# A decoder block with a mixture of experts: what stands between its attention stage and its expert stage

### Which function is being tuned?

```python
x = x + attention(layernorm(x))            # 16 tiles
x = x + wkv(w, u, layernorm(x), ctx)       # 16 tiles
n = layernorm(x)
scores = einsum('btd,ed->bte', n, Wg)      # 8 experts
topk_s, topk_i = top_k(scores, 2)
probs = softmax(topk_s)
for e in range(8):
    h = silu(n @ W1[e].T) * (n @ W2[e].T)  # 352 hidden
    y = y + w[..., e:e+1] * (h @ W3[e].T)
x = x + y
```

### What does the change do?

Expert 0 is filled up a second time, after tile 14: a second count on TensorE (`count_picks(B - 1)`) and a second `fill_up` on VectorE raise its run to 512 rows (`fuller`), so that its fourth slot, the first main one, is complete without tile 15. The row numbers of that slot are loaded by themselves (`main_rows`), and GpSimd issues the first gather before tile 15's entries. The second main slot is either expert 0's or, if that has one main slot only, expert 1's: both columns are loaded without reading a register, and VectorE chooses by the count (`second_id`). The load of expert 1's last weight half waits for the first gather, and its pieces are split after the second slot's rows are taken. `first_id` stands ahead of `slot_table`, and the third early slot's scatter behind the third gather. Left out of the diff below are the new buffers and constant, the `short_ok` count in two waits, and the new arguments of the calls for the first fill.

```diff
@@ -197,10 +199,12 @@
                         work(i - stage)
                 body(i, at)
 
-        def slots(eng, body):
+        def slots(eng, body, between=None):
 
             n = eng.value_load(nslot[0:1, 0:1], min_val=E - 3, max_val=NS - 4) + (EARLY + 3)
             body(EARLY + 1, True, False, False)
+            if between:
+                between()
             body(EARLY + 2, True, True, True)
             with eng.Fori(EARLY + 3, n) as k:
                 body(k, True, True, True)
@@ -286,8 +290,8 @@
                 g = pick_of[e]
                 if e == 0:
                     pool.wait_ge(s["table_in"], 16)
-                if e == 11:
-                    pool.wait_ge(s["first_in"], 16)
+                if e == 11 or e == B - 1:
+                    pool.wait_ge(s["first_in"], 16 if e == 11 else 32)
                 pool.wait_ge(s["dest_ok"], g + 1)
                 pool.wait_ge(s["wt_ok"], 2 * g + 2)
                 for k in range(2):
@@ -341,9 +345,9 @@
                 nc.gpsimd.indirect_dma_start(xn[:], None, x3_dram, bass.IndirectOffsetOnAxis(ap=idg[:, 0:1], axis=0)).then_inc(s["m_xg"], 16)
 
             def first_gather():
-                pool.wait_ge(s["x3_out"], 16 * B)
+                pool.wait_ge(s["x3_out"], 16 * (B - 1))
                 pool.wait_ge(s["m_idg"], 1)
-                pool.wait_ge(s["m_xT"], 1)
+                pool.wait_ge(s["m_xT"], 3)
                 gather()
 
             def second_gather():
@@ -406,12 +410,12 @@
             scatter_early(0)
             enter(13)
             enter(14)
+            first_gather()
             enter(15)
             scatter_early(1)
-            first_gather()
-            scatter_early(2)
             second_gather()
             third_gather()
+            scatter_early(2)
             pool.wait_ge(s["x2_out"], 16 * 11)
             pool.wait_ge(s["x2_late"], 16 * (B - 11))
             pool.wait_ge(s["spare_out"], 32)
@@ -474,20 +478,22 @@
                 sp.wait_ge(s["entry_out"], 32 * 11)
                 sp.dma_start(first[:], slot_rows[:, 0:EARLY]).then_inc(s["first_in"], 16)
 
+            def main_rows():
+                sp.wait_ge(s["entry_out"], 32 * (B - 1))
+                sp.wait_ge(s["zero_ok"], 1)
+                sp.dma_start(tokens[:, 0:1, :], slot_rows[:, EARLY:EARLY + 1, :]).then_inc(s["first_in"], 16)
+
             def slot_rows_in(e):
 
                 if e == 0:
                     sp.wait_ge(s["entry_out"], 32 * B)
-                    sp.wait_ge(s["zero_ok"], 1)
-                    a = 0
+                    sp.dma_start(tokens[:, 1:B - EARLY, :], slot_rows[:, EARLY + 1:B, :]).then_inc(s["tokens_in"], 16)
+                    sp.dma_start(other_row[:], slot_rows[:, B:B + 1, :]).then_inc(s["tokens_in"], 16)
                 else:
                     sp.wait_ge(s["begins_ok"], 1)
-                    sp.wait_ge(s["tokens_in"], 16 * e)
+                    sp.wait_ge(s["tokens_in"], 16 * (e + 1))
                     a = sp.value_load(begins[0:1, e:e + 1], min_val=1, max_val=NS - 1)
-                n = B - EARLY if e < 1 else B
-                c = 16 * e + B - n
-                into = tokens[:, 0:n, :] if e == 0 else tokens[:, bass.ds(a, n), :]
-                sp.dma_start(into, slot_rows[:, c:c + n, :]).then_inc(s["tokens_in"], 16)
+                    sp.dma_start(tokens[:, bass.ds(a, B), :], slot_rows[:, 16 * e:16 * e + B, :]).then_inc(s["tokens_in"], 16)
 
             def ctx_in(c):
                 wait_prev(sp, s["qv_ok"], c)
@@ -530,9 +536,12 @@
             x2_to_out(15)
             x3_to_rows(15)
             load_second(0)
+            main_rows()
             slot_rows_in(0)
+            slot_rows_in(1)
+            sp.wait_ge(s["m_xg"], 16)
             load_second(1)
-            for e in range(1, E):
+            for e in range(2, E):
                 slot_rows_in(e)
             for e in range(2, E):
                 for half in range(2):
@@ -687,9 +696,11 @@
                 n = b - a
                 pe.wait_ge(s["picked_ok"], g + 1)
                 pe.wait_ge(s["run_ok"], b)
+                if a == B - 1:
+                    pe.wait_ge(s["raise_ok"], 2)
                 wait_prev(pe, s["sc_ok"], len(gated))
                 wait_prev(pe, s["place_ok"], g)
-                wait_prev(pe, s["short_ok"], len(counted))
+                wait_prev(pe, s["short_ok"], 2 * len(counted))
                 pe.matmul(att[:, 2, E:E + n * E], at["tri"], picked[:, 0:n, :].rearrange("p b e -> p (b e)"), start=True, stop=False)
                 pe.matmul(att[:, 2, E:E + n * E], at["ones"], before[:, g % 2, 0:n, :].rearrange("p b e -> p (b e)"),
                           start=False, stop=True).then_inc(s["rk_ps"], 1)
@@ -749,8 +760,8 @@
                 at(0, proj_v)
             schedule(body, B)
 
-            def count_picks():
-                pe.wait_ge(s["run_ok"], 12)
+            def count_picks(tiles):
+                pe.wait_ge(s["run_ok"], tiles + 1)
                 pe.wait_ge(s["pt_ok"], 4 * B - 1)
                 pe.wait_ge(s["sc_ok"], len(gated))
                 pe.wait_ge(s["place_ok"], len(ranked))
@@ -887,6 +898,7 @@
             gate(14)
             turn_y(15)
             rank(5)
+            count_picks(B - 1)
             early_down(1)
             turn_x3(15)
             gate(15)
@@ -1181,16 +1193,18 @@
             odds(6)
             early_weigh(1)
             early_hhi(2)
+            moe(EARLY, True, False, False)
             split_hi(1, 0)
             split_hi(1, 1)
+            moe(EARLY + 1, False, True, False)
             early_weigh(2)
-            moe(EARLY, True, False, False)
-            split_hi(1, 2)
-            split_hi(1, 3)
-            moe(EARLY + 1, False, True, False)
             act.wait_ge(s["tab_set"], 1)
 
-            slots(act, moe)
+            def last_pieces():
+                split_hi(1, 2)
+                split_hi(1, 3)
+
+            slots(act, moe, last_pieces)
 
         @block.vector
         def _(dve):
@@ -1251,8 +1265,8 @@
             def count(g):
                 a, b = picks[g]
                 dve.wait_ge(s["picked_ok"], g + 1)
-                if a == 11:
-                    dve.wait_ge(s["raise_ok"], 1)
+                if a >= 11 and g % 2 == 0:
+                    dve.wait_ge(s["raise_ok"], 1 if a == 11 else 2)
                 for e in range(a, b):
                     dve.wait_ge(s["run_ok"], e + 1)
                     later = before[:, g % 2, e - a + 1, :] if e + 1 < b else before[:, (g + 1) % 2, 0, :]
@@ -1533,13 +1547,13 @@
                 at(3, gaps)
             schedule(body, B + 1)
 
-            def fill_up():
-
-                dve.wait_ge(s["cnt_ps"], 1)
-                v.tensor_tensor(short[:], at["full"], att[:, 2, 48:48 + E], ALU.subtract).then_inc(s["short_ok"], 1)
-                dve.wait_ge(s["short_ok"], 1)
+            def fill_up(r, goal):
+
+                dve.wait_ge(s["cnt_ps"], r + 1)
+                v.tensor_tensor(short[:], at[goal], att[:, 2, 48:48 + E], ALU.subtract).then_inc(s["short_ok"], 1)
+                dve.wait_ge(s["short_ok"], 2 * r + 1)
                 v.tensor_scalar(short[:], short[:], 0.0, 1.0 / P, ALU.max, ALU.mult).then_inc(s["short_ok"], 1)
-                dve.wait_ge(s["short_ok"], 2)
+                dve.wait_ge(s["short_ok"], 2 * r + 2)
                 v.tensor_tensor(before[:, 0, 0, :], before[:, 0, 0, :], short[:], ALU.add).then_inc(s["raise_ok"], 1)
 
             def early_ids():
@@ -1575,7 +1589,7 @@
                 then(v.tensor_reduce(es, sc, AX_X, ALU.add))
 
             def first_id():
-                dve.wait_ge(s["tokens_in"], 16)
+                dve.wait_ge(s["first_in"], 32)
                 v.tensor_copy(idg[:, 0:1], tokens[:, 0, 0:1]).then_inc(s["m_idg"], 1)
 
             def slot_table():
@@ -1604,11 +1618,14 @@
                 v.memset(hold[:], 0.0).then_inc(s["tab_set"], 1)
 
             def second_id():
+
                 dve.wait_ge(s["tokens_in"], 32)
-                v.tensor_copy(idg[:, 1:2], tokens[:, 1, 0:1]).then_inc(s["m_idg"], 1)
+                then(v.tensor_tensor(choice[:, 0:1], other_row[:, 0, 0:1], tokens[:, 1, 0:1], ALU.subtract))
+                then(v.scalar_tensor_tensor(out=choice[:, 1:2], in0=cnt[:, 0:1], scalar=1.5, in1=choice[:, 0:1], op0=ALU.is_lt, op1=ALU.mult))
+                v.tensor_tensor(idg[:, 1:2], tokens[:, 1, 0:1], choice[:, 1:2], ALU.add).then_inc(s["m_idg"], 1)
 
             def third_id():
-                dve.wait_ge(s["tokens_in"], 48)
+                dve.wait_ge(s["tokens_in"], 64)
                 v.tensor_copy(idg[:, 2:3], tokens[:, 2, 0:1]).then_inc(s["m_idg"], 1)
 
             def low_x(k):
@@ -1728,18 +1746,20 @@
             weigh_group(6)
             place_group(6)
             slots_per_expert()
+            first_id()
             slot_table()
-            first_id()
-            rest_of(dve, 1, 0)
             low_x(EARLY)
             second_id()
```

(22 more changed lines are left out.)

### What did one profiled run look like?

One profiled execution on the slowest core, in us unless ns is written; L12 is line 12 of the kernel. 1 busy time (PEld: TensorE's weight loads), 2 busy tenths in 40 slices (PEclk: granted clock), 3 DMA queues, 4 the chain that ended last, 5 costly groups with the idle time before them and its releaser, 6 DMA issues.

```text
span 652.8 us, 15278 instructions
## 1 busy us (share of the span) xinstructions
PE 594.6 (91%) x4551; PEld 504.2 (77%) x4552; DVE 452.8 (69%) x948; ACT 375.2 (57%) x858; POOL 285.7 (44%) x274
## 2 busy tenths in 40 slices
PE   3999999999999999999979973999999999999990
PEld 2777787788887787888857542899999999999980
DVE  4666899998999989989999984253535454435330
ACT  4666788877888778877788862241514332424210
POOL 1222133322334333335664563274756574738331
PEclk9999999999999999999989986999999999999995
DMA  8700110111111121111144145565656584744422
GB/s 320 293 2 1 33 66 35 49 50 65 42 58 50 50 92 76 50 50 66 35 134 131 49 117 140 193 151 141 149 148 147 139 217 75 211 87 80 80 49 32
DMA packets 26767, 64.50 MB, mean 99 GB/s; under 512 B 5328, under 2 KB 5328, under 8 KB 24656
## 3 DMA queue, kind: packets, MB, share of 16 engines
q1 hardware_dynamic: 17328, 44.19, 19.5%
q0 software_dynamic: 9392, 19.70, 16.2%
HBM read 45.24 MB, written 18.78 MB: 98 GB/s over the span
## 4 chain that ended last, share of the span: by engine, by line
PE 85%; DVE 4%; issue 3%; DMA 3%; ACT 2%; POOL 1%; SPq 0%; ACTq 0%; POOLq 0%; DVEq 0%
PE qk_ps L548 12%; PE qk_ps L550 11%; PE qk_ps L549 11%; PE t L554 7%; PE att L635 5%; PE vp L548 4%; PE vp L550 4%; PE vp L549 4%; PE att L549 4%; PE att L548 3%; PE att L550 3%; PE att L640 3%; PE att L627 3%; PE qk_ps L554 2%; PE att L646 2%
## 5 line engine op out<-in xcount | busy, mean ns | idle before, releaser
L548 PE MATMUL qk_ps<-wbig,xnT_hi 128*128 (+2 forms) x400 | 146.3, 366 | 11.1 <-issue 4.8
L550 PE MATMUL qk_ps<-wbig,xnT_lo 128*128 (+2 forms) x400 | 139.6, 349 | 0.0
L549 PE MATMUL qk_ps<-wbig,xnT_hi 128*128 (+2 forms) x400 | 139.6, 349 | 0.0
L548 PEld LDWEIGHTS qk_ps<-wbig,xnT_hi 128*128 128x128 f32 x400 | 76.4, 191 | 18.6 <-issue 14.6
L550 PEld LDWEIGHTS qk_ps<-wbig,xnT_lo 128*128 128x128 f32 x400 | 76.2, 190 | 5.8
L549 PEld LDWEIGHTS qk_ps<-wbig,xnT_hi 128*128 128x128 f32 x400 | 76.5, 191 | 4.1
L262 POOL TENSOR_TENSOR yT<-num,rden 128x512 f32<-128x512 f32 x16 | 21.2, 1322 | 125.0 <-issue 111.0
L919 ACT ACTIVATE scratch<-att,nb 128x128 f32<-128x128 f32 x256 | 73.4, 393 | 2.1 <-DVE nb L1310 1.9
L1124 ACT ACTIVATE kA<-qk_ps 128x352 f32<-128x352 f32 x34 | 15.8, 464 | 89.5 <-PE qk_ps L550 89.5
L1633 DVE TENSOR_TENSOR qT<-qk_ps,kA 128x352 f32<-128x352 f32 x34 | 17.8, 525 | 68.2 <-ACT kA L1124 68.2
L924 ACT ACTIVATE scratch<-att 128x512 f32<-128x512 f32 x64 | 38.1, 595 | 31.7 <-PE att L635 31.0
(11 more groups left out here) (201 smaller groups left out, 1499.1 us busy)
## 6 DMA issues: line engine op xcount, KB each, us to landing
wraw<-w_moe SPq DMA_DIRECT2D x16, 1088.0 KB, 5.2
vT<-ctxT SPq DMA_DIRECT2D x16, 256.0 KB, 2.6
ctx_rows<-ctx SPq DMA_DIRECT2D x16, 256.0 KB, 3.1
y_out<-xres SPq DMA_DIRECT2D x16, 256.0 KB, 2.1
x3n_rows<-x3n SPq DMA_DIRECT2D x16, 256.0 KB, 2.0
xres<-x SPq DMA_DIRECT2D x2, 1536.0 KB, 13.9
scratch<-w_qkv SPq DMA_DIRECT2D x4, 512.0 KB, 7.5
scratch<-w_qkv SPq DMA_DIRECT2D x1, 1024.0 KB, 10.6
```

The costliest lines, as they stand in the source:

```text
L548: pe.matmul(dst, hi[:, k, :], w_hi, start=first, stop=False)
L549: pe.matmul(dst, hi[:, k, :], w_lo, start=False, stop=False)
L550: return pe.matmul(dst, lo[:, k, :], w_hi, start=False, stop=last)
```

### How fast was the old version?

| | |
|---|---|
| median of 3 runs | 657.46 us (654.84 to 658.86) |
| profiled execution: its time, its span | 654.49 us, 652.8 us |
| PE busy | 594.6 us (91%) |
| DVE busy | 452.8 us (69%) |
| ACT busy | 375.2 us (57%) |
| POOL busy | 285.7 us (44%) |
| weights of the experts, 16 loads | 1088.0 KB each, median 5.2 us from issue to landing |
| PE's wait for the first main slot's rows | 8.3 us |
| second to fifth wait of PE, 340 to 430 us | 2.7, 1.6, 1.3, 1.3 us |
| PE's waits after 404 us | 1.6, 1.4, 0.7, 0.6 us |

### What was expected?

Between attention and the main-slot loop, the prediction took the kernel to wait for one transfer, the first main slot's gather. 5.1 us gained less 2.4 lost gave net 2.7 off 657.46, so 654.8 us, range 650.5 to 659.5.

### Faster or slower?

Run time went up by 1.4%.

The changed kernel took 665.41 us (median of 4 runs, 663.55 to 666.18) against 656.15 us before (4 runs, 652.72 to 658.86). The ratio is 1.0136, with a 95% interval of 1.0094 to 1.0179: it is slower by 9 us, where the prediction had it 2.7 us faster. The profiled span grew from 652.8 to 663.7 us. PE's busy time grew too, from 594.6 to 603.8 us, with 4553 matmuls against 4551: part of them ran at a lower clock.

A forecast was written before the change was run, and what follows sets the result against it.

The forecast's parts named there:

- the term: At the first main slot: gather issued near 392, landing near 396, first matmul near 399; 5.1 us gained in the sum.
- the second term of the sum "5.1 gained, 2.4 lost": Before the second main slot: weight half collides with its gather, third id's row load waits; start 409.7, 2.4 us lost.
- Afterwards TensorE hardly waits, so what reaches the second slot's start moves the end one for one: From the second main slot to the end: its net 2.7 us gain was to reach the kernel's end in full.
- The strongest way to the other side: Second slot's collision and third id cost 6.94 us rather than 2.4, ScalarE's weight pieces another 2; time about 661.3 us.
- The other 2 us of that way: Weight pieces now in ScalarE's path ahead of the first down projection were to add 2 us.

### Why was the prediction wrong?

The prediction was 654.8 us, 650.5 to 659.5; the kernel took 665.4, against 656.2 before. The main cause of the slowdown is that the change makes every row load but the first one late. Tile 15's entries now wait for the first slot's row load and stand behind its gather, so the load of the second slot's rows went from 391.55 to 400.85 us. The loss has two parts, 4.9 and 6.0 us.

The first part is the second slot. The prediction had its first matmul at 409.7, and it came at 415.83, against 412.44 before, while the first slot had gained 3.9 us. Its matmuls then started at half clock, so that it ended 4.9 us late. With tile 15's entries put ahead of the first gather in the changed kernel, and nothing else, the second slot came 4.2 us earlier, counted from the same instruction in both traces; that is 0.9 us ahead of the kernel before.

The second part is a collision one stage later. The two weight loads of expert 2 stand in the queue behind all row loads, and moved with them from 414.05 to 424.82, onto the fifth gather. This took 8.75 us instead of 3.5; TensorE waited 2.9 us and then ran at half clock for 6, which cost 3 more, so that the next slot was 6.0 us later still. With the same collision put into the kernel before, it alone cost 4.7 us in the trace (659.75 against 655.81 us); with these two loads moved off that gather in the changed kernel, 4.85 us came back in the trace (662.04 against 665.41 us, with overlapping intervals).

Point by point:

- The first gather, free of the weight half, was to land near 396 and the first matmul to come near 399, for a gain of 5 us. It took 3.3 us against 6.94, landed at 397.8, and the matmul came at 400.18: 3.9 us gained. That the gather would be short without the weights beside it was right. But it was issued at 394.51 and not near 392, no earlier than before (394.28), because the first id is read behind tile 15's slot counts and these slipped by more than the 2 us said, so the gain is that of the shorter gather alone and the term was 1.2 us too large.
- The second count was said to delay tile 15's turn by about 2 us. It came 3.9 us later. The wait and the count let the down projection start 2.75 us later, and it then took 4.76 us instead of 2.82, at a granted clock of 0.59. These 1.9 us were not foreseen, and the wait is not shown to be their cause: the clock had fallen to 0.58 before the wait began, and in the kernel before, with only the two weight loads of expert 2 issued later, which act 40 us further on, the same projection took 4.30 us without any count in front of it. For the second slot this made no difference: with the down projection ahead of the count the addresses of the entries came 2.6 us earlier, and the second slot did not move.
- The weight half was to meet the second gather, and the third slot's row load to stand behind it. Both happened: the gather took 5.9 us, and the third id was read at 411.29. Moving the half behind the second gather gained only 0.3 us at the second slot, as it then met the third gather.
- The step that failed is the second term of the sum "5.1 gained, 2.4 lost". It priced only what collides with the second gather and what holds the third id, and put the way of tile 15's entries and of the second slot's row load at nothing. It measured 7.3 us: from the first slot's first matmul to the second's took 15.65 us instead of 8.39. What it left out is that GpSimd works off its instructions in order here: a gather placed in front of the entries waits for its id, with GpSimd idle for 7.6 us, and the entries left 4.1 us after their addresses were written. With the entries ahead of the gather the same stretch took 10.36 us, so 2.0 us were lost, near the 2.4. The diff also added a wait of these entries for the first row load, which the prediction did not count either; with the entries and the down projection both moved forward, it held them for 2.6 us.
- "Afterwards TensorE hardly waits, so what reaches the second slot's start moves the end one for one" failed as well. The second slot was 3.4 us late and the span 10.9 us longer: 1.5 by the half clock of its matmuls, 6.0 by the collision. The slots behind it have room for a gather of 3.5 us but not for one of 8.8, and the timing of the queue decided which they got.
- The strongest way to the other side, 661.3 us, let the second gather's collision and the third id cost 6.94 us. That is near the 7.3 measured, but by luck: most of the 7.3 is the late entries, and the gather beside the weight half took 5.9 us. The other 2 us of that way, for the weight pieces in ScalarE's path, did not come: TensorE was busy throughout from 415.8 to 424.0, over the first slot's down projection. The collision of the two weight loads one stage later was in neither account.

The Trainium skill ("DMA: Bandwidth & Descriptors", section "Queues, rings and completion order") says that each DMA engine takes turns between the queues that have work for it, a packet at a time. The traces agree in that a gather is slowed by loads of another queue: beside the two weight loads of expert 2, on the same queue as all plain loads, it took 7.1 to 8.8 us instead of 3.2 to 3.5. Whether by such turns, they don't show.

Not settled: how the changed kernel would stand with the late entries and the collision both gone. Both kernels with the entries ahead of the first gather still had the two weight loads near the fifth gather (waits of 1.3 and 2.8 us). Also open is what lowered the clock near 378 us, in some executions and not in others.

### What carries over to other kernels?

Before you put a waiting instruction earlier in an in-order queue, list what stands behind it and when each of these could have gone; the price is the wait times everything behind it, and it is paid later than where the gain shows. Follow the shift through the queues to the next large transfer: two loads of 1 MB that move by 10 us may land on a gather with little room (here one took 5.3 us longer than usual, and TensorE waited for 2.9 of them). A collision is only removed if the load goes where no gather on the path starts; put behind one gather, it met the next.

### What did the runs show of the hardware?

- A gather of 128 rows takes 3.2 to 3.5 us here with no weight load near, and also when a pair of 1088 KB loads is issued 0.9 us after it (413.13 in the kernel before). Issued from 0.4 us ahead of the pair to 0.4 us behind it, it took 7.7 to 8.8 us; 1.9 and 2.5 us behind it, still 7.9 and 7.1; 5.8 us behind it, 3.5 again. Beside a single load of 1088 KB it took 5.9 us (issued 0.04 us ahead of it) and 6.94 us (1.24 us behind it).
- A wait of TensorE can cost more than its length. The wait of 2.9 us at 433 was followed by 6 us at a granted clock of 0.50, and waits of 2.85 and 2.76 us at the same place in two other kernels by 5.5 us at 0.69 and 0.68. Behind waits of 1.26 and 1.07 us the clock stayed at 1.00. The Trainium skill ("TensorE: Matmul & The Clock Gate", section "What's actually happening") puts the array's clock down to how busy it has been, with 1.2 and 2.4 GHz as its levels. The traces agree there: 0.50 behind the wait of 2.9 us, and 1.00 from 421 to 424 us, with TensorE busy throughout since 415.8.
- The same instructions need not find the same clock in two executions. The early down projection took 2.82 us at 1.00 in one trace, and 4.30 us at 0.50 and then 0.79 in another whose program differs only later.
- A load of 1 KB of row numbers, issued 0.73 us behind a 1088 KB weight load of the same queue, took 4.8 us. Issued 5.6 us behind it, in the changed kernel, it took 1.5.
